# Two attention blocks and a feed-forward in one kernel: row maxima carried as three bf16 terms, and new engine orders

**Trace summary.** One profiled execution on the slowest core, in us unless ns is written; L12 is line 12 of the kernel. 1 busy time (PEld: TensorE's weight loads), 2 busy tenths in 40 slices (PEclk: granted clock), 3 DMA queues, 4 the chain that ended last, 5 costly groups with the idle time before them and its releaser, 6 DMA issues.

```text
span 86.9 us, 2116 instructions; the slowest of 8 cores (86.1 to 86.9 us)
## 1 busy us (share of the span) xinstructions
PE 75.8 (87%) x901; PEld 56.7 (65%) x901; DVE 50.0 (58%) x123; ACT 42.5 (49%) x74; POOL 20.7 (24%) x35
## 2 busy tenths in 40 slices
PE   3968968998999999999999969599997999999910
PEld 1335636674886869796778846467654999899800
DVE  1030589998008594607699697699997822170070
ACT  6002033217798822386969220892989351743400
POOL 6900000500000203910000400994026326020020
PEclk9999999999999999999999999999999999999998
DMA  0989999889998000000000000000000000001001
GB/s 1 306 162 331 343 352 270 182 174 290 354 370 317 8 0 4 0 8 0 0 8 0 0 0 8 0 0 0 4 8 0 0 0 0 0 8 60 0 0 60
DMA packets 2457, 7.88 MB, mean 91 GB/s; under 512 B 272, under 2 KB 528, under 8 KB 2064
## 3 DMA queue, kind: packets, MB, share of 16 engines
q1 hardware_dynamic: 2448, 7.75, 29.6%
HBM read 7.48 MB, written 0.26 MB: 89 GB/s over the span
## 4 chain that ended last, share of the span: by engine, by line
PE 57%; DVE 16%; issue 9%; DMA 7%; ACT 3%; POOL 2%; SPq 1%; POOLq 1%; DVEq 0%
PE ps L248 55%; DMA qk<-in_qk 7%; DVE rneg L778 7%; DVE probs L796 3%; ACT probs L583 2%; PE ps L251 2%; POOL rstd L1099 2%; DVE xn L825 1%; DVE acc L799 1%; DVE stats L819 1%; SPq L239 1%; POOLq L162 1%; DVE out_rows L838 1%; ACT l_kT L589 1%; ACT sa_normT L607 1%
## 5 line engine op out<-in xcount | busy, mean ns | idle before, releaser
L583 ACT ACTIVATE probs<-ps 128x1024 f32<-128x1024 f32 x24 | 23.6, 1026 | 8.7 <-PE ps L248 8.7
L1099 POOL TENSOR_TENSOR rstd<-mv,neg_half 128x1 f32<-128x1 f32 x8 | 5.1, 635 | 49.2 <-DVE mv L822 49.2
L796 DVE TENSOR_SCALAR probs<-probs 128x1024 f32<-128x1024 f32 x16 | 11.4, 728 | 4.1 <-ACT probs L583 4.1
L778 DVE TENSOR_REDUCE rneg<-ps 128x4 f32<-128x1024 f32 x8 | 9.4, 1219 | 1.0 <-PE ps L248 1.0
L248 PEld LDWEIGHTS ps<-ca_normT,w 128*128 128x128 f32 x64 | 8.4, 191 | 0.7 <-issue 0.2
L799 DVE STREAM_TRANSPOSE acc<-ps 128x256 f32<-128x256 f32 x12 | 5.2, 437 | 6.1 <-PE ps L248 6.0
L248 PE MATMUL ps<-ca_normT,w 128*128 128x128 f32 x64 | 8.7, 277 | 0.0
L819 DVE BATCH_NORM_STATS2 stats<-ps 128x6 f32<-128x256 f32 x8 | 3.5, 433 | 8.7 <-PE ps L248 8.7
L248 PE MATMUL ps<-w,hidden 128*128 128x256 f32 x32 | 8.4, 380 | 0.0
L612 ACT ACTIVATE hidden<-ps,wo_pack 128x128 f32<-128x128 f32 x16 | 5.5, 369 | 5.3 <-PE ps L248 5.2
L248 PEld LDWEIGHTS ps<-w,hidden 128*128 128x128 f32 x32 | 5.4, 191 | 0.4
(11 more groups left out here) (96 smaller groups left out, 126.8 us busy)
## 6 DMA issues: line engine op xcount, KB each, us to landing
w<-in_L_xattn_w SPq DMA_DIRECT2D x2, 1024.0 KB, 19.1
rows<-in_rows SPq DMA_DIRECT2D x1, 1152.0 KB, 15.6
sa_in<-in_sa_in SPq DMA_DIRECT2D x1, 768.0 KB, 9.1
ca_kv<-in_ca_kv SPq DMA_DIRECT2D x1, 512.0 KB, 10.2
xq_pack<-in_xq SPq DMA_DIRECT2D x1, 386.0 KB, 3.7
ck<-in_ck SPq DMA_DIRECT2D x1, 384.0 KB, 5.6
wo_pack<-in_wo_l SPq DMA_DIRECT2D x1, 266.5 KB, 7.1
qk<-in_qk SPq DMA_DIRECT2D x1, 256.0 KB, 6.4
```

Of the source, the lines that this page charges most:

```text
L583: nc.scalar.activation(probs[2 * t + kt][:, 2 * p:2 * p + 2, :], ps[:, at:at + 2, :], ACT.Exp, scale=SCALE).then_inc(*ph.exp_done.next(t, ...
L778: nc.vector.tensor_reduce(rneg[:, t, half, 2 * p:2 * p + 2, :], ps[:, at:at + 2, :].rearrange("p j (e n) -> p j e n", e=EO), AX.X, ALU.max ...
L796: nc.vector.tensor_scalar(at, at, CLIP_LO, CLIP_HI, ALU.max, ALU.min).then_inc(*ph.clip_done.next(t, kt, p))
L1099: nc.gpsimd.tensor_tensor(rstd[:, t:t + 1], mv[:, t, 1:2], neg_half[:, t:t + 1], ALU.pow).then_inc(*rstd_done.next(t))
```

**Starting point.**

| | us |
|---|---|
| median of 3 runs | 89.52 |
| the three runs | 88.73, 89.52, 98.49 |
| the profiled execution | 88.68 |
| its span, from the first to the last instruction, slowest core | 86.9 |
| spans of the eight cores | 86.1 to 86.9 |
| busy in that span: TensorE products | 75.8 (87%) |
| TensorE weight loads | 56.7 (65%) |
| VectorE | 50.0 (58%) |
| ScalarE | 42.5 (49%) |
| GpSimd | 20.7 (24%) |

**Task.**

```python
def _L0_xattn_ref(v, k, q, Wv, bv, Wk, bk, Wq, bq, Wo, bo, gamma, beta):   # EPS = 1e-06
    V = split_heads(v @ Wv + bv)
    K = split_heads(k @ Wk + bk)
    Q = split_heads(q @ Wq + bq)
    scores = jnp.einsum('bhqd,bhkd->bhqk', Q, K) / jnp.sqrt(jnp.float32(d))
    attn = jax.nn.softmax(scores, axis=-1)
    ctx = jnp.einsum('bhqk,bhkd->bhqd', attn, V)
    ctx = ctx.transpose(0, 2, 1, 3).reshape(B, S, D)
    out = ctx @ Wo + bo + q
    mu = jnp.mean(out, axis=-1, keepdims=True)
    var = jnp.var(out, axis=-1, keepdims=True)
    return gamma * (out - mu) * jax.lax.rsqrt(var + EPS) + beta

def _L1_xattn_ref(main_seq, condition_seq, mask, ...):
    # masked_softmax: e = exp(clip(scores, -50, 50)), masked by query, over its sum
    a = mha(main_seq, main_seq, main_seq, sa_wq, sa_wk, sa_wv, sa_wo, mask)
    x = layer_norm(main_seq + a, g1, be1)
    a = mha(x, condition_seq, condition_seq, ca_wq, ca_wk, ca_wv, ca_wo, None)
    x = layer_norm(x + a, g2, be2)
    ff = jax.nn.gelu(x @ w1 + b1, approximate=False) @ w2 + b2
    x = layer_norm(x + ff, g3, be3)
    return x
```

**Modification.** The negated maxima become three bf16 terms in place of two fp32r ones: a rounded copy, the fp32 rest, the rest rounded, and what remains of it, four VectorE operations for a tile in place of two. The turn becomes a plain product with a bf16 identity, and `subtract_max` a product of three bf16 rows in place of two fp32r rows. `negT` and `ones` are bf16 too. Beside that, the orders of TensorE, ScalarE, VectorE and GpSimd, some waits, and nearly all PSUM banks are laid out anew in all four phases. In l0, `turn_neg(1)` now comes after the first `attend`, the first three terms are made after a later `row_max`, and `max_scores(1, 0)` is issued ahead of `turn_neg(0)`. The amount of work in sa, ca and ff is unchanged. The diff, cut to the terms and to the order of l0:

```diff
 BANKS = {
-    "l0": {"q": (0, 7), "k": (6, 7), "v": (6, 7), "turn": (6, 3),
-           "max": {(0, 0): (0, 4), (0, 1): (0, 2), (1, 0): (0, 2), (1, 1): (4, 2)},
-           "scores": {(0, 0): (0, 6), (0, 1): (6, 4), (1, 0): (2, 4), (1, 1): (2, 6)}, "acc": ((0, 1), (1, 0)),
-           "out": (4, 5), "xnT": ((3, 2), (1, 7))},
-    "sa": {"q": (0, 1), "k": (4, 0), "v": (6, 0),
-           "scores": {(0, 0): (4, 2), (0, 1): (4, 6), (1, 0): (2, 6), (1, 1): (4, 2)}, "acc": ((1, 0), (2, 1)),
-           "out": (0, 5), "xnT": ((0, 4), (4, 5))},
-    "ca": {"q": (4, 0), "k": (4, 2), "v": (1, 0),
-           "scores": {(0, 0): (0, 2), (0, 1): (2, 6), (1, 0): (0, 6), (1, 1): (2, 6)}, "acc": ((4, 1), (5, 0)),
-           "out": (4, 1), "xnT": ((2, 3), (2, 3))},
-    "ff": {"up": {(t, f): bank for t, banks in enumerate(((4, 6, 0, 7, 7, 3, 4, 0), (4, 0, 2, 3, 7, 3, 0, 0)))
+    "l0": {"q": (0, 1), "k": (0, 1), "v": (0, 1), "turn": (1, 3),
+           "max": {(0, 0): (2, 4), (0, 1): (6, 2), (1, 0): (6, 2), (1, 1): (4, 6)},
+           "scores": {(0, 0): (0, 6), (0, 1): (2, 4), (1, 0): (0, 4), (1, 1): (6, 0)}, "acc": ((2, 3), (5, 4)),
+           "out": (2, 3), "xnT": ((1, 2), (4, 1))},
+    "sa": {"q": (0, 6), "k": (2, 1), "v": (5, 7),
+           "scores": {(0, 0): (6, 2), (0, 1): (0, 4), (1, 0): (2, 4), (1, 1): (0, 4)}, "acc": ((7, 6), (0, 1)),
+           "out": (6, 4), "xnT": ((0, 5), (4, 5))},
+    "ca": {"q": (5, 2), "k": (7, 0), "v": (6, 0),
+           "scores": {(0, 0): (0, 2), (0, 1): (0, 6), (1, 0): (6, 0), (1, 1): (4, 6)}, "acc": ((0, 1), (7, 3)),
+           "out": (2, 2), "xnT": ((6, 0), (7, 6))},
+    "ff": {"up": {(t, f): bank for t, banks in enumerate(((6, 0, 1, 3, 1, 0, 3, 0), (0, 2, 3, 7, 6, 1, 3, 6)))
                    for f, bank in enumerate(banks)},
-           "down": (5, 1)},
+           "down": (5, 4)},
...
         rneg = sb("rneg", [P, T, HALVES, ROWTILES, EO])
-        negpad = sb("negpad", [P, T, HALVES, EO, P], F32R)
-        negT = [sb(f"negT{t}", [P, 4 * P], F32R) for t in range(T)]
-        ones = sb("ones", [P, P], F32R)
+        rest = sb("rest", [P, T, HALVES, EO, ROWTILES])
+        negpad = sb("negpad", [P, T, HALVES, EO, P], BF16)
+        negT = [sb(f"negT{t}", [P, 4 * P], BF16) for t in range(T)]
+        ones, ident16 = sb("ones", [P, P], BF16), sb("ident16", [P, P], BF16)
         probs = [sb(f"probs{u}", [P, ROWTILES, 4 * P]) for u in range(4)]
...
                     for e in range(EO):
                         n = 2 * half + e
-                        last = turn(ps[:, l0.bank["turn"][t], n * P:(n + 1) * P], negpad[:, t, half, e, :].bitcast(F32))
+                        last = mm(ps[:, l0.bank["turn"][t], n * P:(n + 1) * P], negpad[:, t, half, e, :], ident16[:], n == 0, n == 3,
+                                  shared=True)
                 last.then_inc(*l0.neg_turned.next(t))
...
             def subtract_max(t, kt):
                 for j in range(ROWTILES):
-                    at, bank = slice(32 * j, 32 * j + 2), l0.bank["scores"][t, kt][j // 2] + j % 2
+                    at, bank = slice(32 * j, 32 * j + 3), l0.bank["scores"][t, kt][j // 2] + j % 2
                     last = mm(ps[:, bank, :], ones[at, :], negT[t][at, :], False, True, shared=True)
                     if j % 2:
                         last.then_inc(*l0.scores_full[j // 2].next(t, kt))
...
             project_half(l0, "q", 0)
             pe.wait_ge(loaded["ck0"], 16)
+            pe.wait_ge(*l0.q_out.at(0))
             project_half(l0, "k", 0)
             pe.wait_ge(loaded["qk1"], 16)
             project_half(l0, "q", 1)
-            pe.wait_ge(*l0.q_out.at(0))
             pe.wait_ge(*l0.k_out.at(0))
             max_scores(0, 0)
             pe.wait_ge(*l0.q_out.at(1))
@@ -364,36 +370,37 @@
             pe.wait_ge(*l0.k_out.at(1))
             max_scores(0, 1)
             pe.wait_ge(loaded["wv_l0"], 16)
-            pe.wait_ge(*l0.v_seeded.at(0))
-            project_v(l0, 0)
-            pe.wait_ge(*l0.max_done.at(0, 1, 1))
-            max_scores(1, 1)
             pe.wait_ge(*l0.v_seeded.at(1))
             project_v(l0, 1)
-            pe.wait_ge(ident_ready, 1)
+            pe.wait_ge(*l0.max_done.at(0, 1, 0))
+            max_scores(1, 1)
+            project_v(l0, 0)
+            pe.wait_ge(*l0.max_done.at(1, 1, 1))
+            max_scores(1, 0)
+            pe.wait_ge(loaded["ca_kv"], 16)
+            pe.wait_ge(*l0.v_out.at(0))
+            project_half(ca, "k", 1)
+            pe.wait_ge(ident16_ready, 1)
             pe.wait_ge(*l0.neg_low.at(0))
             turn_neg(0)
-            pe.wait_ge(*l0.max_done.at(1, 1, 1))
-            max_scores(1, 0)
+            pe.wait_ge(*l0.max_done.at(1, 0, 1))
+            scores(l0, 0, 1)
             pe.wait_ge(*l0.negT_out.at(0))
-            pe.wait_ge(*l0.max_done.at(1, 1, 0))
-            scores(l0, 0, 1)
             subtract_max(0, 1)
-            pe.wait_ge(loaded["ca_kv"], 16)
-            pe.wait_ge(*l0.max_done.at(1, 0, 1))
-            project_half(ca, "k", 1)
+            pe.wait_ge(*l0.max_done.at(1, 0, 0))
+            scores(l0, 0, 0)
+            subtract_max(0, 0)
+            pe.wait_ge(*l0.exp_done.at(0, 1, 0))
+            attend(l0, 0, 1, 0, first=True)
             pe.wait_ge(*l0.neg_low.at(1))
             turn_neg(1)
-            pe.wait_ge(*l0.exp_done.at(0, 1, 0))
-            scores(l0, 0, 0)
-            subtract_max(0, 0)
+            pe.wait_ge(*l0.exp_done.at(0, 0, 0))
+            attend(l0, 0, 0, 0)
+            pe.wait_ge(*l0.exp_done.at(0, 1, 1))
+            scores(l0, 1, 0)
             pe.wait_ge(*l0.negT_out.at(1))
-            scores(l0, 1, 0)
             subtract_max(1, 0)
-            pe.wait_ge(*l0.exp_done.at(0, 0, 0))
-            attend(l0, 0, 1, 0, first=True)
             attend(l0, 0, 1, 1, first=True)
-            attend(l0, 0, 0, 0)
             pe.wait_ge(*l0.exp_done.at(0, 0, 1))
             attend(l0, 0, 0, 1)
...
             evac_v(l0, 0)
-            seed_v(1)
-            act.wait_ge(*l0.v_full.at(1))
-            evac_v(l0, 1)
+            act.wait_ge(*ca.k_full.at(1))
+            evac_k_half(ca, 1)
             act.wait_ge(*l0.neg_turned.at(0))
             load_neg(0)
             act.wait_ge(*l0.scores_full[0].at(0, 1))
             exp(l0, 0, 1, 0)
-            act.wait_ge(*ca.k_full.at(1))
-            evac_k_half(ca, 1)
+            act.wait_ge(*l0.scores_full[0].at(0, 0))
+            exp(l0, 0, 0, 0)
             exp(l0, 0, 1, 1)
             act.wait_ge(*l0.neg_turned.at(1))
             load_neg(1)
-            act.wait_ge(*l0.scores_full[0].at(0, 0))
-            exp(l0, 0, 0, 0)
-            act.wait_ge(*l0.scores_full[1].at(0, 0))
             exp(l0, 0, 0, 1)
             act.wait_ge(*l0.scores_full[0].at(1, 0))
             exp(l0, 1, 0, 0)
+            act.wait_ge(resid0_ready, 1)
+            act.wait_ge(*l0.acc_turned.at(0, 0))
+            seed_out(l0, 0)
             act.wait_ge(*l0.scores_full[1].at(1, 0))
             exp(l0, 1, 0, 1)
...
-            def halves_of_neg(t):
-                return (negpad[:, t].rearrange("p f e (j c) -> p f e j c", c=32)[:, :, :, :, i] for i in range(2))
-
-            def neg_high_half(t):
-                high, _ = halves_of_neg(t)
-                nc.vector.tensor_copy(high, rneg[:, t].rearrange("p f j e -> p f e j")).then_inc(*l0.neg_high.next(t))
-
-            def neg_low_half(t):
-                high, low = halves_of_neg(t)
-                nc.vector.tensor_tensor(low, rneg[:, t].rearrange("p f j e -> p f e j"), high.bitcast(F32), ALU.subtract
-                                        ).then_inc(*l0.neg_low.next(t))
+
+            def term(t, i):
+                return negpad[:, t].rearrange("p f e (j c) -> p f e j c", c=32)[:, :, :, :, i]
+
+            def neg_high(t):
+                nc.vector.tensor_copy(term(t, 0), rneg[:, t].rearrange("p f j e -> p f e j")).then_inc(*l0.neg_high.next(t))
+
+            def neg_rest(t):
+                nc.vector.tensor_tensor(rest[:, t], rneg[:, t].rearrange("p f j e -> p f e j"), term(t, 0), ALU.subtract
+                                        ).then_inc(*l0.neg_rest.next(t))
+
+            def neg_middle(t):
+                nc.vector.tensor_copy(term(t, 1), rest[:, t]).then_inc(*l0.neg_middle.next(t))
+
+            def neg_low(t):
+                nc.vector.tensor_tensor(term(t, 2), rest[:, t], term(t, 1), ALU.subtract).then_inc(*l0.neg_low.next(t))
...
+            nc.vector.tensor_copy(ident16[:], ident[:]).then_inc(ident16_ready, 1)
...
             row_max(0, 0, 0)
             dve.wait_ge(*l0.max_full[1].at(0, 0))
             row_max(0, 0, 1)
+            dve.wait_ge(*l0.max_full[0].at(0, 1))
+            row_max(0, 1, 0)
             dve.wait_ge(*l0.max_full[1].at(0, 1))
             row_max(0, 1, 1)
-            row_max(0, 1, 0)
-            dve.wait_ge(max_ready, 1)
-            dve.wait_ge(*l0.max_done.at(0, 1, 0))
-            neg_high_half(0)
```

(129 more changed lines are left out.)

154 lines of the change are left out of this document (77 added, 77 removed).

**Outcome.** Change in run time: +1.2%.

| | before | after |
|---|---|---|
| median, us | 89.12 of 4 runs | 89.94 of 4 runs (89.68 to 90.00) |
| profiled execution, us | 88.68 | 89.92 |
| its span, slowest core | 86.9 | 88.1 |
| spans of the eight cores | 86.1 to 86.9 | 86.6 to 88.1 |

The ratio of after to before is 1.0117, with a 95% interval of 1.0076 to 1.0157: about 1.05 us slower, where 1 us faster was forecast. The run of before with 98.49 us was disturbed and is left out of the ratio.

A forecast was written before the change was run, and what follows sets the result against it. TensorE was taken to bound from 21.4 us on, VectorE's row maxima just before. 0.6 (turns) + 0.4 (subtraction) + 0.4 (order) - 0.3 (VectorE) = 1.1 us off about 89.1 gives 88.0; forecast 88.1 us, range 86.6 to 89.8.

The forecast's parts named there:

- the two gains on TensorE: Cheaper bf16 turns and subtraction on TensorE, put at 0.6 us and 0.4 us less.
- a part that stays: The start and the last normalisation, most of the 11 us without products, were taken as unchanged.
- The turns halve, 0.6 us less: Eight fp32 turns, 1.3 us on TensorE, 0.66 us of it on the chain, would halve as bf16 products: 0.6 us less.
- The load of the stationary rows gives 0.4 us in the subtraction: In the subtraction's 2.4 us on TensorE, only the load of the stationary rows would shrink: 0.4 us less.
- The comparison of types: At 512 columns, fp32r products take 578 ns and bf16 ones 567 ns, so columns were said to stream alike.
- Two more VectorE operations per tile cost 0.3 us: About 0.20 us each; covered by attend for the second tile, delaying the first's last row maxima: 0.2 to 0.4 us back.
- 0.7 us won: Net of the bf16 terms: turns 0.6 us and subtraction 0.4 us gained, longer VectorE chain 0.3 us lost.
- The new order wins 0.4 us of the gaps: Of perhaps 4 us of TensorE gaps between start and last normalisation, the new order would remove 0.4 us.
- The prediction's strongest way to the other side: First exponential about 1 us later, attend waiting, bank conflicts adding 1 us: 91.0 us; chance of over 2% slower 0.10.
- the bank conflicts that were feared in ca and ff: Part of the slower case: new PSUM bank conflicts in ca and ff would add another 1 us.

**Why the prediction was wrong.**

The forecast was 88.1 us, from a sum of 1.1 us less; the change is slower by a ratio of 1.0117, about 1.05 us. The largest cause that is shown lies at the start. The new bank table gives the first query and the first key projection the same PSUM bank, so TensorE idles for 1.04 us ahead of the key projection until VectorE has evacuated the query (copied it out of the bank). With a separate bank for the key projection alone, the changed kernel's median core (the median of all core spans) fell from 87.45 to 87.00 us and the ratio to 1.0066; with the shared bank alone, the old kernel became slower by a ratio of 1.0084. And the bf16 terms, that were to bring the gain, are a loss: alone in the old kernel they made it slower by a ratio of 1.0082.

Of the 2.15 us between that sum and the result, 1.0 us are the two gains on TensorE (turns and subtraction), of which next to nothing arrives in the new order; 0.45 us are the start, which stood at nothing; 0.2 us are the order, which gives half of what it was credited with; and some 0.5 us are pauses and late loads on single cores, which no run took away.

**The wait at the start was not in the sum at all.** The diff has it in two lines: the bank table, and the wait for the query's evacuation moved ahead of the key projection. The prediction took the start as a part that stays. The old kernel's key projection waits for its load, up to 1.14 us in the profile, so that part of the new idle time takes the place of an old one: 1.04 us of it cost 0.45 to 0.55 us on the median core. The first query projection takes from 1.03 to 1.91 us from core to core, and what follows now waits for its end: the first score product starts as late as 9.98 us, where 9.13 was the latest before. The time is that of the slowest core.

**"The turns halve, 0.6 us less" counted both tiles and an unchanged path.** In the old order a turn of four products fell from 0.59 to 0.32 us, about a half as said, but only the second tile's stands on the path: 0.27 us. In the new order almost none of that arrives. The attend behind the second turn starts 0.55 us after it with bf16 and 0.59 us after it with the old fp32 turn, because with bf16 it waits 0.16 us for ScalarE. The first tile's turn is followed by 0.46 us of waiting for a row maximum.

**"The load of the stationary rows gives 0.4 us in the subtraction" failed outright.** The busy time of the subtraction fell from 2.4 to 1.6 us, but scores with their subtraction came every 1.19 us with bf16 and every 1.20 us with fp32r. What was saved had overlapped the score products ahead of it: the fp32r subtraction starts 0.78 us after its scores, the bf16 one 0.97 us after them, and both end at about 1.38 us. The comparison of types was off too. The 567 ns were the mean of nine products of zeros at the very start of the program, which took 379 to 634 ns each on the slowest core; the bf16 products of the subtraction itself, of the same width, took 376 ns in the change, against 578 ns for the fp32r ones.

**"Two more VectorE operations per tile cost 0.3 us" held in the new order.** There attend does cover the chain of the second tile, as the prediction said: the profile names no wait of TensorE ahead of the second turn any more. The first tile's delays the transposed scores by 0.32 us, and the interval from the first score product to the last rstd (the last normalisation's reciprocal deviation) is 74.57 us with the bf16 terms and 74.26 us with the fp32r ones in the same order. So the price was right, and with nearly nothing to set against it, it is the net effect of the terms: 0.31 us lost where the prediction had 0.7 us won. In the old order the price is three times as high. Each operation on 16 elements takes 0.18 to 0.23 us (but for two stretched ones, told of below), and they follow each other every 0.22 to 0.24 us, but they stand in both serial chains, ahead of the last row maxima and ahead of the second turn. With the terms alone in the old kernel the two delays came to 0.99 us up to the second turn, against 0.27 us given back.

**"The new order wins 0.4 us of the gaps" had the right sign.** With the old terms the same interval falls from 74.47 to 74.26 us: 0.21 us. It does so though the first exponential comes later. The prediction's strongest way to the other side named that delay (about 1 us; it is 1.34 us from the first score product on). In the old kernel such a delay alone, made by one changed wait, does cost 1.03 us; in the new order most of it is made good. Counted from the first score product, the changed kernel is behind by 0.43 us at the first rstd (l0), by 0.75 at the third (sa), by 0.31 at the fourth, and by 0.10 from the fifth (ca) to the last, on cores without a pause. So the bank conflicts that were feared in ca and ff do not show: the delay shrinks up to ca's first rstd and stays the same from there on.

**The sum by the runs**, on the median core: 0.45 for the start, 0.31 for the terms, 0.21 back from the order, 0.55 us in all, where 0.75 was measured; the slowest core adds some 0.3 us. These last 0.5 us are not explained by the start and the terms. With both taken away together, by a bank of its own for the key projection and the fp32r terms in the new order, the median core was within 0.05 us of the old kernel, yet the ratio was 1.0131 (1.0057 to 1.0204), as the slowest cores stood at 87.6 to 88.9 us. Two things are seen in the traces, and both come with the new order. TensorE pauses for 0.24 to 0.80 us, with nothing named by the profile, on 7 of the 32 cores profiled with the new order, each time behind the 17th product of the same attend in l0; none of the 24 cores profiled with the old order and punctual first transposed scores has a longer interval than the others. And two loads, `first_rows` and `ca_kv`, now stand ahead of l0's work: on one core both came late, and the first transposed scores started 2.57 us later for it. No run moved those loads or the pause alone, so what share of the loss each has stays open.

**What to carry to other kernels.**

When a diff lays out PSUM banks anew, list for each product the last reader of its bank, from the first instruction on: one shared bank at the start cost 0.45 us here, more than half of what the median core lost. Price a cheaper product by the pitch of the sequence that it stands in, not by the busy time of its group, and a longer chain on another engine by each place where it is waited for. With eight cores and the slowest one counting, an order that puts work behind another load is paid for on the core where that load is late: here one core of 32, but with 2.57 us.

**What the runs showed of the hardware.**

**The granted clock after a pause.** In the old kernel with late first transposed scores, TensorE idled for 1.46 us on every core, up to some 19.6 to 20.0 us. On cores 0, 1 and 5, whose intervals are the longer ones, the mean clock was 0.981. On core 0 the rows show it at half, 1.2 in place of 2.4 GHz. Core 0, by stretch (us, busy us of each engine, granted clock, DMA share, GB/s):

```profile
...
18.00:20.00 2.00, 0.54 (x12) 0.48 (x12) 1.83 (x3) 0.00 (x0) 0.00 (x0) 1.00 0.93 258
20.00:22.00 2.00, 2.00 (x23) 1.48 (x16) 0.99 (x4) 1.02 (x1) 0.00 (x0) 0.79 0.88 252
22.00:24.00 2.00, 2.00 (x10) 1.40 (x12) 0.00 (x0) 1.26 (x3) 0.00 (x0) 0.50 0.91 290
24.00:26.00 2.00, 2.00 (x40) 1.70 (x33) 0.00 (x0) 1.11 (x3) 0.00 (x0) 0.86 1.14 374
...
```

It cost these cores 76.84 - 75.50 = 1.34 us more than the others, which had the same pause; core 3 kept 1.00 in the same stretches. In the five executions of this kernel 12 of 40 cores had a mean clock of 0.974 to 0.981 and spans of 88.8 to 89.9 us; the other 28 had 0.988 or more and 87.5 to 88.2 us. The Trainium skill, "TensorE: Matmul & The Clock Gate", Part 1, says that the gate knows two states, half and full; this trace agrees, with 0.50 between 22 and 24 us. Why some cores were held back and others were not is open.

**VectorE beside GpSimd.** The copy of the identity to bf16 (128x128) took 2.33 us on core 1 of the changed kernel and 0.88 us on core 4. VectorE's timeline of core 1:

```profile
...
2.17 2.33 DVE L862 CAST ident<-ident 128x128 bf16<-128x128 f32 x1
```

And of core 4:

```profile
...
2.18 0.88 DVE L862 CAST ident<-ident 128x128 bf16<-128x128 f32 x1
...
```

GpSimd's memsets run without a break from 1.88 to 4.4 us on core 1, and to 4.5 us on core 4. On core 1 the long copy ends at 4.50 us, 0.08 us after the last memset (4.42). On core 4 the copy ends at 3.06 us, 0.08 us after the memset of `negpad` (2.98), and the memset behind it takes 0.60 us in place of 0.52. Two operations on 16 elements were stretched in the same way beside GpSimd's `beta_b`: the second term's copy took 0.62 us on core 1 and 0.20 us elsewhere, the last subtraction 0.80 us on core 2 and 0.23 us elsewhere. The Trainium skill, "SBUF — State Buffer", Terms, says that VectorE and GpSimd share a port pair which is "held for the full instruction"; these ends agree with that. No product waited for any of them: the copy of the identity is done by 4.5 us, and the stretched operations belong to the second tile, whose turn stands behind attend.

**Many small VectorE operations.** The Trainium skill, "VectorE: DVE Perf Modes", Rules for kernel authors, advises for chained operations to "Minimize op *count*, not sems". The terms agree: four operations on 16 elements took 0.92 us from 20.97 to 21.89 us, and two before took 21.33 - 20.91 = 0.42 us.
